# A layernorm's weight and deviation applied in one operation from PSUM, its shift folded into the biases behind it

### What is the reference?

```python
def ffn_layer(x, g, bln, W1, b1, W2, b2):          # DIM 128, W1 128 x 682, W2 341 x 128
    mu = x.mean(-1, keepdims=True)
    var = ((x - mu) ** 2).mean(-1, keepdims=True)
    xn = (x - mu) / jnp.sqrt(var + 1e-05) * g + bln
    hg = xn @ W1 + b1
    a, gate = jnp.split(hg, 2, -1)
    return a * jax.nn.gelu(gate, approximate=False) @ W2 + b2

for i in range(DEPTH):                              # 6
    x = attn_layer(shift_tokens(x), Wqkv[i], q_scale[i], k_scale[i], Wo[i]) + x
    x = ffn_layer(shift_tokens(x), ln_g[i], ln_b[i], W1[i], b1[i], W2[i], b2[i]) + x
```

### Which lines change?

The product by the weight ahead of the variance is gone, and the mean of the squares goes to the other columns of the bank, so that the centred tokens stay in PSUM. `normed` is one operation: centred tokens (from PSUM) times weight times reciprocal deviation. The shift is no longer added there. Instead, once for each layer, TensorE multiplies the six column chunks of the first matrix by the layer's shift (six products of one column, placed ahead of the first output projection of the layer), and VectorE adds the six columns to the biases of that layer in two small operations behind `middle`.

```diff
@@ project_out (TensorE)
                 if g == 0 and n:
                     e.wait_ge(f_mid, n // QUADS)
+                    e.wait_ge(f_fold, (n // QUADS + 1) // 2)
+                if g == 0 and j == 0:
+                    e.wait_ge(s_wf[l % 2], 48 * (l // 2 + 1))
+                    shift = CO[:, l * NV + C_B:l * NV + C_B + 1]
+                    for k in range(2):
+                        for i, (o, w) in enumerate(FCH):
+                            e.matmul(PS[0:w, B_WO, HALF + 3 * k + i:HALF + 3 * k + i + 1],
+                                     W1[:, l % 2, k * FI + o:k * FI + o + w], shift, start=True, stop=True)
@@ variance (TensorE)
-                e.wait_ge(f_xg, f + 1)
-                e.matmul(PS[:, B_FFN, 0:HALF], MEAN, c2[:, :], start=True, stop=True).then_inc(f_var, 1)
+                e.wait_ge(f_sq, f + 1)
+                e.matmul(PS[:, B_FFN, HALF:2 * HALF], MEAN, c2[:, :], start=True, stop=True).then_inc(f_var, 1)
@@ gate (TensorE)
-                if f % 2 == 0:
-                    e.wait_ge(s_wf[l % 2], 48 * (l // 2 + 1))
@@ deviation (ScalarE)
-                e.activation(rstd[:, :], PS[:, B_FFN, 0:HALF], ACT.Ln, bias=KC[:, 2:3]).then_inc(f_ln, 1)
+                e.activation(rstd[:, :], PS[:, B_FFN, HALF:2 * HALF], ACT.Ln, bias=KC[:, 2:3]).then_inc(f_ln, 1)
@@ middle (VectorE), behind its last operation
-            def gains(f):
-                l = f // 2
-                e.wait_ge(f_sq, f + 1)
-                e.tensor_scalar(xg[:, :], PS[:, B_FFN, 0:HALF], CO[:, l * NV + C_G:l * NV + C_G + 1], None,
-                                ALU.mult).then_inc(f_xg, 1)
+                if j == 0:
+                    for w, a in ((P, 0), (FI - 2 * P, 2)):
+                        k = 1 if a else 2
+                        b = CO[0:w, l * NV + C_B1A:l * NV + C_B1A + 6].rearrange("p (k i) -> p k i", k=2)[:, :, a:a + k]
+                        i = e.tensor_tensor(b, PS[0:w, B_WO, HALF:HALF + 6]
+                                            .rearrange("p (k i) -> p k i", k=2)[:, :, a:a + k], b, ALU.add)
+                    i.then_inc(f_fold, 1)
@@ normed (VectorE)
-                e.tensor_tensor(xg[:, :], xg[:, :], rstd[:, :], ALU.mult).then_inc(f_n, 1)
-                e.wait_ge(f_n, f + 1)
-                e.tensor_scalar(hl[:, :], xg[:, :], CO[:, l * NV + C_B:l * NV + C_B + 1], None,
-                                ALU.add).then_inc(f_h, 1)
+                e.scalar_tensor_tensor(out=hl[:, :], in0=PS[:, B_FFN, 0:HALF],
+                                       scalar=CO[:, l * NV + C_G:l * NV + C_G + 1], in1=rstd[:, :],
+                                       op0=ALU.mult, op1=ALU.mult).then_inc(f_h, 1)
@@ VectorE's list of stages
-                (quantize, 7, 3), (sums, 4, 1), (gains, 1, -1), (quantize, 7, 4), (keys, 4, 2),
+                (quantize, 7, 3), (sums, 4, 1), (quantize, 7, 4), (keys, 4, 2),
```

More of the change, by code:

```diff
@@ L111, in build @@
         rstd = sb("rstd", [P, HALF])
-        xg = sb("xg", [P, HALF])
         hl = sb("hl", [P, HALF])
@@ L216, in build @@
         f_sq = sem("f_sq")
-        f_xg = sem("f_xg")
+        f_fold = sem("f_fold")
         f_var = sem("f_var")
@@ L220, in build @@
         f_rs = sem("f_rs")
-        f_n = sem("f_n")
         f_h = sem("f_h")
```

### What did one profiled run look like?

How to read it: one execution, slowest core, us unless ns; L and a number is a source line. 1 busy time by engine, 2 the same in 40 slices (tenths; PEclk the granted TensorE clock), 3 DMA queues, 4 the chain that set the end, 5 groups by cost and what they waited for, 6 DMA issues and landing times. The chain is left out here.

```text
span 471.7 us, 18460 instructions; the slowest of 8 cores (467.2 to 471.7 us)
## 1 busy us (share of the span) xinstructions
PE 403.5 (86%) x7636; PEld 324.9 (69%) x7636; DVE 347.4 (74%) x867; ACT 314.7 (67%) x959; POOL 221.3 (47%) x235
## 2 busy tenths in 40 slices
PE   6879887799898989898989898989898887786886
PEld 6767666577776777677767777777676775564676
DVE  2579987658676767777777777777776758999396
ACT  2368742567878787878787778777878774555250
POOL 4063342657474747484848484845453102444010
PEclk9989999799999999999999999999999999999899
DMA  7991006000023002400140015000000000000000
GB/s 173 304 325 36 0 1 179 3 3 4 1 92 138 3 3 74 155 4 3 47 182 3 3 34 196 3 3 3 3 4 3 3 0 2 0 1 1 2 1 13
DMA packets 10479, 23.72 MB, mean 50 GB/s; under 512 B 1086, under 2 KB 8476, under 8 KB 9628
## 3 DMA queue, kind: packets, MB, share of 16 engines
q1 hardware_dynamic: 10396, 22.54, 14.8%
HBM read 22.40 MB, written 0.13 MB: 48 GB/s over the span
## 5 line engine op out<-in xcount | busy, mean ns | idle before, releaser
L678 ACT ACTIVATE SH<-PS,nb,rq 128x64 f32<-128x64 f32 x192 | 75.1, 396 | 35.1 <-DVE nb L803 35.0
L935 POOL TENSOR_TENSOR qk<-t,rt 128x512 f32<-128x512 f32 x48 | 61.0, 1271 | 46.5 <-DVE t L778 46.3
L926 POOL TENSOR_TENSOR rt<-rt,LT 128x512 f32<-128x512 f32 x48 | 61.4, 1279 | 26.1 <-DVE rt L768 25.9
L458 PE MATMUL PS<-XS,WL 128*128 128x128 f32 x384 | 55.2, 288 | 3.8 <-issue 2.0
L458 PEld LDWEIGHTS PS<-XS,WL 128*128 128x128 f32 x384 | 47.5, 195 | 10.8 <-issue 6.2
L943 POOL TENSOR_TENSOR SH<-SH,rs 128x256 f32<-128x256 f32 x48 | 29.3, 611 | 51.7 <-DVE rs L812 51.7
L1012 PE MATMUL PS<-kT,qz 128*128 128x256 f32 x128 | 34.8, 411 | 12.9 <-DVE SH L1167 7.1
L644 ACT ACTIVATE sq<-PS 128x512 f32<-128x512 f32 x48 | 28.6, 596 | 17.1 <-DVE rt L768 17.0
L789 DVE TENSOR_SCALAR rq<-rn 128x4 f32<-128x4 f32 x48 | 10.7, 222 | 38.9 <-ACT rn L666 38.9
L490 PE MATMUL PS<-sq,MAT 128*128 128x256 f32 x96 | 32.5, 421 | 7.3 <-ACT sq L644 6.8
L1012 PEld LDWEIGHTS PS<-kT,qz 128*128 128x128 f32 x128 | 24.2, 202 | 19.4 <-DVE SH L1167 9.1
(11 more groups left out here) (192 smaller groups left out, 962.4 us busy)
## 6 DMA issues: line engine op xcount, KB each, us to landing
WL<-in_wl SPq DMA_DIRECT2D x6, 2048.0 KB, 9.8
WB<-in_w SPq DMA_DIRECT2D x8, 512.0 KB, 8.9
W<-in_f SPq DMA_DIRECT2D x6, 341.0 KB
WM<-in_wmod SPq DMA_DIRECT2D x2, 384.0 KB, 7.1
W<-in_f SPq DMA_DIRECT2D x6, 128.0 KB
TAB<-in_tabs SPq DMA_DIRECT2D x1, 512.0 KB, 5.1
WG<-in_wgu SPq DMA_DIRECT2D x2, 128.0 KB, 5.0
W<-in_f SPq DMA_DIRECT2D x6, 42.5 KB
```

What stands on the lines that cost most here:

```text
L458: m = e.matmul(PS[:, n % 2, i * HALF:(i + 1) * HALF], WL[:, l % 2, w:w + P], x, start=True, stop=True)
L678: x = e.activation(pe_[:, p, u * DH:(u + 1) * DH], PS[:, B_SCORE, u * DH:(u + 1) * DH], ACT.Exp, bias=nb[:, p, u:u + 1], scale=rq[:, n % 4 ...
L926: e.tensor_tensor(x, x, table, ALU.mult).then_inc(s_t2, 1)
L935: e.tensor_tensor(qk[:, p, :], t1[:, p, :], rt[:, p, :], ALU.add).then_inc(s_add, 1)
```

### How long did it take before?

| what | value |
|---|---|
| median of 3 runs | 472.9 us (472.47 to 474.78) |
| the profiled execution: its own time | 473.74 us |
| the profiled execution: span of its slowest core | 471.7 us (the cores: 467.2 to 471.7) |
| busy share of the span: TensorE, weight loads, VectorE, ScalarE, GpSimd | 86%, 69%, 74%, 67%, 47% |
| within 102 to 380 us (the local transformer): TensorE, VectorE, ScalarE, GpSimd busy | 249.25, 204.58, 220.99, 160.22 us of 278.00 |
| granted TensorE clock within 102 to 380 us | 1.00 |

### Faster or slower?

New time over old: 1.0062, so slower.

The change made the kernel slower: 476.37 us (median of 14 executions) against 473.33 us for the kernel before, ratio 1.0062 with a 95% interval of 1.0043 to 1.008, that is 2.9 us more. The profiled execution took 476.49 us at a span of 474.3 us; its cores took 466.3 to 474.3 us, against 467.2 to 471.7 us before.

A forecast was written before the change was run, and what follows sets the result against it. TensorE was taken to set the local transformer's pace. A gain of 5 to 11 us against about 6.4 us of products gave +1.4 to -4.6 us, taken as -1.9: 471.0 us, range 467.5 to 474.0.

The forecast's parts named there:

- a wait that goes: Ahead of the first matrix: TensorE's 0.9 us wait goes, saving 0.43 to 0.9 us per pass, 5 to 11 us.
- products that come: Ahead of the output projection: six one-column products cost about 1.0 us a layer, 1.4 in the first, about 6.4 us.
- The other side that was named: Local transformer passes: ScalarE gives back all but 0.3 us each, products cost 8.4 us; +4.8 us, 477.7 us; slower 0.14.

### Why was the prediction wrong?

The prediction said 471.0 us, 0.4% less than before; measured were 476.37 us, 0.6% more, outside its range. Its two terms, a wait that goes and products that come, were right in kind. What made the kernel slower is what it put at nothing: falls of TensorE's clock behind the new products (2.6 us) and stalls of TensorE while weights are loading (3.4 us, with the falls of the clock behind them).

**The gain was sized rightly, towards its low end.** It took the waiting of 0.9 us ahead of the first matrix to vanish and 0.43 to 0.9 us of it to reach the end of each pass. In undisturbed passes the new layernorm without the products brings 0.60 us (23.83 to 23.23) and 0.47 us (23.93 to 23.46), and the kernel with the new operation alone, the shift left out, took 468.74 us, 5.0 us less than before.

**The price of the six products was taken too high.** It was put at 1.0 us a layer, their 1.4 us less a gap of 0.41 us. In undisturbed passes they cost 0.40 us (23.86 against 23.46). Both terms together give 0.67 us a layer in the change's favour, so the sum of the prediction, which asked only for durations on the path, would have been beaten: with the weight loads left out and the products 64 columns wide, so that neither stalls nor falls of the clock are left, the changed kernel is 3.0 us faster than the kernel before without the loads (468.44 against 471.41 us).

**The step that failed: both terms counted durations at the clock of the trace of before and without stalls of TensorE, and the change altered both.** This is the main cause of the slowdown, in two parts that the runs separate:

- *The one-column products, in the denser pass, bring TensorE's clock down.* With the weight loads left out and no stall on any core, the granted clock still fell to 1.2 GHz at 15 of the 48 places where the products stand, each time 1.0 to 1.7 us behind the first of them; the projection that follows took 1.92 instead of 1.06 us. With products of 64 columns, the same in number and about the same in duration, it never fell. The difference is 2.6 us (471.07 against 468.44), and with the loads in place 2.7 us (ratios 1.0062 and 1.0004, times 473 us). One-column products are not enough by themselves: every pass of the kernel before has runs of 32 of them in its norms (0.43 us), and its clock held. The Trainium skill, in "TensorE: Matmul & The Clock Gate", Part 1, says that the array's clock is gated between 1.2 and 2.4 GHz by a block that watches how busy it has been. The traces agree on the two levels, 0.50 and 1.00; the profile shows TensorE nearly always busy ahead of these falls (1.90 of 2.00 us in one), so its busy time alone does not foretell them.
- *Stalls of TensorE while weights are loading.* With the new layernorm and the products in place, TensorE stops in the middle of the norms, up to 2.83 us at a time, where the kernel before had no stall over 0.92 us; behind four of the six stalls over 1 us the clock fell too, and a pass with both took up to 29.08 us instead of 23.86. With the new operation alone the longest stall was 1.74 us, so it needs no product; with the products merely added to the kernel before it was 1.29 us. That stalls grow because the wait of 0.9 us is gone is therefore argued, not shown. With the loads left out every stall over 0.45 us was gone and the changed kernel took 5.2 us less (ratio 0.9953 against 1.0062), the kernel before 1.8 us less (0.9961): the change pays 3.4 us more for the same loads.

These three differences (3.0 us less undisturbed, 2.6 us more for the clock behind the products, 3.4 us more for the loads) lead from one kernel to the other step by step, so that they add up to the measured slowdown of about 3 us is no check of them. By an estimate from the intervals of the ratios, each is uncertain by 1.5 to 2 us. As the time is that of the slowest of eight cores, a disturbance on two or three cores is paid by all: the fastest core of the profiled execution needed 466.3 us, less than any core of the kernel before in its own profiled execution (467.2 us at the least).

**The stalls are late instructions.** The profile gives them no releaser, but its DMA queues show them. The queue that it calls q8 instruction moves packets of 16384 bytes, 61 in the span. Core 4 of the changed kernel, TensorE's timeline around the longest stall:

```profile
189.67 0.43 PE L493 MATMUL PS<-MAT,sq 128*32 128x1 f32 x30
192.92 0.20 PE L493 MATMUL PS<-MAT,sq 128*32 128x1 f32 x2 [2.83 <-issue]
```

Its DMA queues (packets, MB, share of the engines), first from 182.55 to 190.60 us, then from 190.70 to 191.80 us:

```profile
q1 hardware_dynamic: 129, 2.06, 76.9%
q14 instruction: 1, 0.01, 0.2%
...
q1 hardware_dynamic: 12, 0.03, 13.2%
q8 instruction: 1, 0.02, 5.5%
```

While 2 MB of weights passed, no packet of q8 came for 8 us; one ran from 190.73 to 191.70 us, and TensorE went on at 192.92. The eight traces hold 48 such stalls over 0.45 us between 100 and 350 us, all of them in the five kernels with the loads. Every one ended 1.05 to 1.58 us behind the end of a packet of q8. Counted along TensorE's instructions in the trace, any two of them stand a multiple of 256 instructions apart (two stalls of one core 2304 apart, for example, with nine packets landing from the one to the other), so one packet holds 256 instructions and every stall stands at the same place in a block. The Trainium skill, in "Runtime: NRT & Kernel Launch", section "Instruction fetch mechanics", says that each engine's sequencer fetches its program by DMA in blocks, and that this is "mostly hidden". The traces agree on the blocks; here it was not always hidden: stalls of up to 2.83 us came while the loads ran, and none over 0.45 us without them.

**The other side that was named was not the one that came.** The prediction's way to a slower kernel was ScalarE giving back all but 0.3 us of each pass while the products cost their full 8.4 us. More than that arrived, 0.47 to 0.60 us of each pass, and the products cost 0.40 us a layer. ScalarE did give back a part: on core 0, in one layer of 48 us, TensorE waited 0.8 us for it ahead of the scores in the kernel before, and 1.1 us with the new operation alone.

**What stays open.** In the kernel before with the products merely added, the clock fell at 6 places of 48 and only 2 behind the first layer, against 13 of 48 in the change, 12 of them behind the first layer. Which place brings it down changes from core to core and from layer to layer; no run shows what decides. No run moved the products to another place either.

### What carries over to other kernels?

When an engine that is busy nearly all the time gets new work, ask not only how long it takes but what it does to the granted clock of the work behind it: 1.25 us of one-column products cost 0.40 us by duration and 1.0 to 1.4 us more each time the clock fell. Look at what runs beside a wait before its whole length is counted as gain: here TensorE's instructions came late while weights were loading, and stalls took back part of what was won. Where an engine stops and the profile names no releaser, look for its instruction packets among the DMA queues. Read the spans and the granted clock of all cores, not only of the slowest: here cores of 466.3 us beside cores of 474.3 us, where the kernel before spread from 467.2 to 471.7 us, showed that something had come on top of the plain sum, and only on some cores.

### What did the hardware show that was not expected?

- Twelve passes of 128x1 last about as long as twelve of 128x64 (1.25 and 1.31 us), but only behind the narrow ones, in kernels without any stall, did the clock fall to 1.2 GHz (15 of 48 places against none).
- All 48 stalls over 0.45 us stood at the same place in a block of 256 TensorE instructions and ended 1.05 to 1.58 us behind the end of an instruction packet of 16384 bytes.
- Which cores stall changes: in the profiled execution of the change, cores 0, 2, 4 and 6 had all the stalls over 1 us and took 471.0 to 474.3 us, the others 466.3 to 468.4 us; with the products left out such stalls fell on cores 1, 2, 3 and 7.
- The operation from SBUF to SBUF that the change removed (adding the shift) took 0.286 us at best and 1.17 us at the median, beside a GpSimd product that ran at the same time; the new one, reading PSUM, never took more than 0.352 us in the profile of the change, beside GpSimd work too.
